# Softmax denominators copied by ScalarE and inverted by VectorE in batches

### What is the reference?

```python
attn = jnp.einsum('bhnd,bhmd->bhnm', fake_quant(q), fake_quant(k)) * scale
attn = jax.nn.softmax(attn, axis=-1)
out = jnp.einsum('bhnm,bhmd->bhnd', attn, fake_quant(v))
out = out.transpose(0, 2, 1, 3).reshape(B, N, C)
oq = fake_quant(out)          # per tensor: needs min and max of out over all 32 images
pw = fake_quant(proj_w, axis=0)
return oq @ pw.T + proj_b
```

### What does the change do?

For images in LATER, ScalarE (`sums`) copies the 16 denominators of a half image from pM to `rden_of`, behind the first exponential of group 0 and of group 2. VectorE (`inverted`) takes the reciprocals of a whole batch in place, in slot 3 two images after the batch's last. VectorE's extremes (`most`, `least`) move from slots 1 and 2 (9 and 10) to 2 and 3 (10 and 11), and wait for the copy (`s_nc`) in place of the transposes. Z moves from slots 4 and 12 to 5 and 13, addq from 5 and 13 to 6 and 14. Z also waits for the copy, and GpSimd's multiplication waits for the inversion (`s_batch` counts three steps per batch). Images in DIRECT keep their reciprocals on VectorE.

```diff
@@ GpSimd, scale_batch
                         pool.wait_ge(s_norm, 2 * BATCHES[b][-1] + 2)
+                        pool.wait_ge(s_batch, 3 * b + 1)
@@ TensorE, Z and the slots
                             pe.wait_ge(s_norm, 2 * n + m - 2)
+                            pe.wait_ge(s_nc, 2 * n + m - 2)
...
-                            if slot == 4:
+                            if slot == 5:
                                 Z(n, 1)
-                            if slot == 12 and n + 1 < B:
+                            if slot == 13 and n + 1 < B:
                                 Z(n + 1, 0)
@@ ScalarE
+                    src = pM[:, :].rearrange("p (u e) -> p u e", e=32)
+
+                    def sums(n, h):
+
+                        act.wait_ge(s_r, 2 * n + h + 1)
+                        k = LATER.index(n)
+                        if k >= 16 and k % 8 == 0:
+
+                            act.wait_ge(s_batch, 3 * (k // 8 - 1))
+                        nc.scalar.copy(rden_of[:, cols_of(n, h)], src[:, :, D]).then_inc(s_nc, 1)
+
-                    def exps(n, g):
-                        for h2 in range(2):
+                    def exps(n, g, halves=range(2)):
+                        for h2 in halves:
...
                     for n in range(B):
-                        exps(n, 0)
+                        exps(n, 0, (0,))
+                        if n - 1 in LATER:
+                            sums(n - 1, 0)
+                        exps(n, 0, (1,))
                         if n > 0:
                             evac(n - 1, 1)
                         exps(n, 1)
-                        exps(n, 2)
+                        exps(n, 2, (0,))
+                        if n - 1 in LATER:
+                            sums(n - 1, 1)
+                        exps(n, 2, (1,))
                         evac(n, 0)
@@ VectorE
                     def denominators(n, h):
                         dve.wait_ge(s_r, 2 * n + h + 1)
-                        o = rden[h][:, :] if n in DIRECT else rden_of[:, cols_of(n, h)]
-                        nc.vector.reciprocal(o, src[:, :, D]).then_inc(s_nc, 1)
+                        nc.vector.reciprocal(rden[h][:, :], src[:, :, D]).then_inc(s_nc, 1)
+
+                    def inverted(b):
+
+                        cols = slice(256 * (b % 2), 256 * (b % 2) + 32 * len(BATCHES[b]))
+                        dve.wait_ge(s_nc, 2 * BATCHES[b][-1] + 2)
+                        nc.vector.reciprocal(rden_of[:, cols], rden_of[:, cols]).then_inc(s_batch, 1)
...
                     def most(n, h):
 
+                        dve.wait_ge(s_nc, 2 * n + h + 1)
                         nc.vector.reduce_max(most_of[:, cols_of(n, h)], src[:, :, 0:D], AXX)
...
-                                if slot in (1, 9):
-                                    denominators(n - 1, h)
-                                    if n - 1 in DIRECT:
+                                if n - 1 in DIRECT:
+                                    if slot in (1, 9):
+                                        denominators(n - 1, h)
                                         norm(n - 1, h)
-                                    else:
+                                    if slot in (2, 10):
+                                        minimum(n - 1, h)
+                                else:
+                                    if slot in (2, 10):
                                         most(n - 1, h)
-                                if slot in (2, 10):
-                                    if n - 1 in DIRECT:
-                                        minimum(n - 1, h)
-                                    else:
+                                    if slot in (3, 11):
                                         least(n - 1, h)
-                            if slot == 5:
+                            if slot == 3:
+                                for b in range(len(BATCHES)):
+                                    if n == BATCHES[b][-1] + 2:
+                                        inverted(b)
+                            if slot == 6:
                                 addq(n, 1)
...
-                            if slot == 13 and n + 1 < B:
+                            if slot == 14 and n + 1 < B:
                                 addq(n + 1, 0)
```

More of the change, by code:

```diff
@@ L756, in head_of, with cols_of @@
                 return HEADS[c]
+            def cols_of(n, h):
+                k = 32 * (LATER.index(n) % 16) + 16 * h
+                return slice(k, k + 16)
             def attn_of(n):
@@ L1138, in _ @@
                     src = pM[:, :].rearrange("p (u e) -> p u e", e=32)
-                    def cols_of(n, h):
-                        k = 32 * (LATER.index(n) % 16) + 16 * h
-                        return slice(k, k + 16)
                     def denominators(n, h):
                         dve.wait_ge(s_r, 2 * n + h + 1)
-                        o = rden[h][:, :] if n in DIRECT else rden_of[:, cols_of(n, h)]
-                        nc.vector.reciprocal(o, src[:, :, D]).then_inc(s_nc, 1)
+                        nc.vector.reciprocal(rden[h][:, :], src[:, :, D]).then_inc(s_nc, 1)
[3 more added lines that the diff above has]
+                        nc.vector.reciprocal(rden_of[:, cols], rden_of[:, cols]).then_inc(s_batch, 1)
                     def norm(n, h):
@@ L1173, in extremes @@
                         k = 2 * len(DIRECT) + b
-                        dve.wait_ge(s_batch, 2 * b + 1)
+                        dve.wait_ge(s_batch, 3 * b + 2)
                         nc.vector.reduce_max(omx[:, k:k + 1], most_of[:, cols], AXX)
-                        dve.wait_ge(s_batch, 2 * b + 2)
+                        dve.wait_ge(s_batch, 3 * b + 3)
                         nc.vector.tensor_reduce(omn[:, k:k + 1], least_of[:, cols], AXX, ALU.min)
```

### What does the profiler show before the change?

How to read it: one execution, slowest core, us unless ns; L and a number is a source line. 1 busy time by engine, 2 the same in 40 slices (tenths; PEclk the granted TensorE clock), 3 DMA queues, 4 the chain that set the end, 5 groups by cost and what they waited for, 6 DMA issues and landing times. The chain is left out here.

```text
span 901.8 us, 19645 instructions; the slowest of 8 cores (892.7 to 901.8 us)
## 1 busy us (share of the span) xinstructions
PE 843.0 (93%) x7453; PEld 542.8 (60%) x7453; DVE 690.6 (77%) x1473; ACT 514.4 (57%) x669; POOL 446.9 (50%) x609
## 2 busy tenths in 40 slices
PE   4999999999978999999999999999998799999996
PEld 4999999788843333333333333333333468888885
DVE  4777656689997899999999999999996534445433
ACT  3545444778710777788888887777777122232221
POOL 4348322476765554467776775555530312322423
PEclk9999999999998999999999999999999988999999
DMA  7855542298652323432332212222100101211221
GB/s 192 222 176 184 201 161 87 96 302 327 260 201 80 117 78 127 135 120 93 127 110 83 77 53 80 83 83 73 56 10 1 48 15 50 63 39 49 82 70 37
DMA packets 30892, 100.32 MB, mean 111 GB/s; under 512 B 4144, under 2 KB 6320, under 8 KB 30672
## 3 DMA queue, kind: packets, MB, share of 16 engines
q1 hardware_dynamic: 30800, 99.08, 33.7%
HBM read 67.54 MB, written 27.33 MB: 105 GB/s over the span
## 5 line engine op out<-in xcount | busy, mean ns | idle before, releaser
L1126 DVE TENSOR_REDUCE neg_max<-pS 128x2 f32<-128x512 f32 x512 | 334.3, 685 | 20.2 <-PE pS L936 6.2
L1070 ACT ACTIVATE probs<-pST,exp_scale 128x1024 f32<-128x1024 f32 x256 | 279.9, 1119 | 103.5 <-PE pST L963 103.3
L997 PE MATMUL pO<-probs,V 128*32 128x256 f32 x2048 | 163.2, 391 | 1.1 <-ACT ot L1077 1.1
L915 PE MATMUL pS<-K,Q 32*128 32x256 bf16 x516 | 100.6, 273 | 8.0 <-DVE neg_max L1126 2.0
L936 PE MATMUL pS<-K 128*128 128x256 bf16 x508 | 98.8, 276 | 9.8 <-DVE neg_max L1126 6.5
L1368 POOL TENSOR_TENSOR prod_lo<-raw,prod_hi 128x512 fp32r<-128x512 f32 x36 | 46.6, 1294 | 123.4 <-ACT prod_hi L1437 123.4
L963 PE MATMUL pST<-qT,K 32*128 32x256 bf16 x1024 | 100.1, 272 | 0.0
L915 PEld LDWEIGHTS pS<-K,Q 32*128 32x128 bf16 x516 | 30.1, 92 | 106.2 <-DVE neg_max L1126 64.9
L277 POOL TENSOR_TENSOR gray_lo<-gray,gray_hi 128x516 fp32r<-128x516 f32 x32 | 41.7, 1303 | 81.7 <-ACT gray_hi L316 81.6
L846 POOL TENSOR_SCALAR neg_max_parts<-neg_max 128x16 bf16<-128x16 f32 x64 | 16.7, 261 | 129.7 <-DVE neg_max L1126 129.7
L1453 ACT ACTIVATE K<-pG 128x512 f32<-128x512 f32 x36 | 21.5, 598 | 103.1 <-PE pG L1536 103.1
(11 more groups left out here) (284 smaller groups left out, 1906.7 us busy)
## 6 DMA issues: line engine op xcount, KB each, us to landing
xin<-x SPq DMA_DIRECT2D x32, 768.0 KB, 4.4
raw<-qkv_scratch SPq DMA_DIRECT2D x32, 768.0 KB, 4.6
qkv_scratch<-qk SPq DMA_DIRECT2D x16, 1024.0 KB, 5.4
qkv_scratch<-vt SPq DMA_DIRECT2D x16, 512.0 KB, 3.6
weight_of_expert<-expert_weights_scratch SPq DMA_DIRECT2D x30, 256.0 KB, 3.2
K<-Q SPq DMA_DIRECT2D x64, 64.0 KB, 2.0
gate_raw<-gate_t SPq DMA_DIRECT2D x4, 576.0 KB, 5.3
up_raw<-up_t SPq DMA_DIRECT2D x4, 576.0 KB, 5.6
```

Source lines behind the costliest of these rows:

```text
L915: return nc.tensor.matmul(pS[c % 2][:, qt, :], Q[r][rows, g, qt * P:qt * P + P], K[r][rows, g, :], start=True, stop=True)
L997: last = nc.tensor.matmul(pO[32 * j:32 * j + 32, g % 2, :], V[r][:, kt, 8 * (g // 2) + 2 * j + g % 2, :], pr_[g % 2][:, j, kt, :], start=( ...
L1070: nc.scalar.activation(pr_[g % 2][:, 2 * h2:2 * h2 + 2, :, :], pST[h2][:, :, :, :], ACT.Exp, scale=esc[:, 0:1]).then_inc(s_exp, 1)
L1126: nc.vector.tensor_reduce(nm[n % 2][:, :, h], pS[c % 2][:, :, :], AXX, ALU.max, negate=True).then_inc(s_red, 1)
```

### How long did it take before?

| | us |
|---|---|
| median of 3 runs (lowest to highest) | 903.64 (899.87 to 913.9) |
| profiled execution, its own time | 903.5 |
| its span on the slowest core (all cores: 892.7 to 901.8) | 901.8 |
| busy TensorE matmul | 843.0 (93%) |
| busy VectorE | 690.6 (77%) |
| busy ScalarE | 514.4 (57%) |
| busy GpSimd | 446.9 (50%) |
| VectorE row maxima of the scores (line 1126), 512 of 685 ns | 334.3 |

### Did it help?

Run time went up by 2.4%.

The kernel with the change takes 930.06 us (median of 4 runs, 922.25 to 935.35) against 903.07 us before (median of 4 runs). The ratio is 1.024, 95% interval 1.0197 to 1.0283: the change makes the kernel about 2.4% slower.

The account below looks back on a forecast made before the run. VectorE was taken to bound attention by a hair, TensorE nearly level. Saving 8.3 us less 1.6 us left 6.7 at best; TensorE taking back about a third left 4.5 us less: 899 us, range 892 to 906.

Parts of the forecast that it names:

- The third term: Attention stage: extremes and transposes, one score unit later, keep their order against each other; the prediction added no time for this.
- the second: VectorE, attention: four inversions of up to 256 columns, at 410 ns each, cost 1.6 us, perhaps more as a division.
- the forecast gain: Whole kernel: about 4.5 us less, from at best 6.7 us saved in the attention stage.
- The gain of the copies: VectorE's queue, images of LATER: 52 reciprocals removed, each holding the queue 0.16 us, 8.3 us in all.
- That TensorE would swallow a third of the gain: Attention: TensorE, 95% busy, should give back something like a third of the 6.7 us, leaving about 4.5 us.
- The feared wait for ScalarE's copies: VectorE's extremes wait for a copy queued behind a 1.11 us exponential: 0.3 us at each of 52, 16 us added, near 913 us.

### Why was the prediction wrong?

The prediction was 899 us, a small gain, and the kernel became about 2.4% slower, mainly because the later slots cost 0.64 us per image. The sum had three terms: VectorE saves 0.16 us at each of 52 reciprocals, four batched inversions cost 1.6 us together, and the moves by one score unit cost nothing, as the extremes and transposes keep their order against each other. Of the 6.7 us left TensorE was to let two thirds through. The third term is the step that failed and made the outcome; the second was too small by far.

- The main cause is the later slots. The kernel before with the extremes, Z and addq moved one score unit later, and nothing else changed, took 921.85 us, ratio 1.0183 (1.014 to 1.0226), and went from 12.62 to 13.26 us per image. With the copies and the inversions kept but everything in its old slot, the kernel took 906.57 us, ratio 1.0019 (0.9992 to 1.0046). The order of extremes and transposes against each other is kept, but not that against TensorE's other work. In slot 12 TensorE has scores to make and then waits for a row maximum; Z(n + 1, 0) stood in this gap. In slot 13 it has a product with V, and Z behind it holds back the scores of slot 14, for which VectorE then waits. Moving this Z and its addq alone, from the old slots, took the distance from 12.41 to 12.80 us, and VectorE's idle time in an image from 0.48 to 0.87 us. The later extremes made the other 0.25 us: with them put back alone the distance was 12.80 instead of 13.05. Little of this is longer waiting (0.87 to 0.93 us idle); some 0.20 us are busy time, as the wait falls into more pieces and an instruction ahead of a stand overlaps with none behind it. That reason is read from the trace and was not tested by itself. Z(n, 1), from slot 4 to 5, made none.
- The batched inversion was sized by a reduction of the same shape, 410 ns. It took 1742 ns for 256 columns, four times as much, and the queue behind it could not hide it: TensorE stood for 1.78 us. On some cores the granted clock fell behind this stand; the image after the first inversion then took 15.42 instead of 13.06 us. With the inversions cut to 16 columns, which leaves the other columns uninverted, the clock stayed at 1.00 on all cores from 450 to 660 us, and the ratio fell from 1.024 to 1.013. The inversions alone undo the gain: with nothing moved, the three images that hold a long one took 7.7 us more on core 0, against 5.5 us from the copies, so the forecast gain would not have come with the old slots either.
- The gain of the copies was sized at 0.16 us for each half image, 0.32 per image. It was 0.21 per image (12.62 to 12.41, and 13.26 to 13.05 with the later slots), 5.5 us over 26 images. The reduction that followed the reciprocal lasted 361 ns behind it and 415 ns without it, and the next row maximum started 0.28 us behind it before and 0.33 us after; so a third of what the reciprocal held (0.05 of 0.16 us) came back. That TensorE would swallow a third of the gain did not show: VectorE's list became 0.32 - 0.10 = 0.22 us shorter per image, and 0.21 arrived. That 52 x 0.16 us less a third is 5.5 us as well is luck: the third was lost in VectorE's queue.
- The feared wait for ScalarE's copies, priced at 913 us, did not come, though the kernel did end on that side. A copy took 165 ns, the profile names no engine that waited for one, and with the extremes one slot earlier, closer to the copies, the distance was the shortest of all.

The account of attention, from the first addq to the last: 398.42 us before and 417.57 with the later slots alone (core 0 of each), so the slots cost 19.2 us; the copies give back 26 x 0.21 = 5.5; the long inversions cost 11.4 on core 2, the slowest core of the change (423.65 with them, 412.29 with them cut). 19.2 - 5.5 + 11.4 = 25.1 us, and 423.65 - 398.42 = 25.2 were measured. The whole span grew by 18.3 us only (901.8 to 920.1), mostly because core 2 reached its first addq 5.7 us earlier than the slowest core of the profile before (285.00 against 290.68).

### What carries over to other kernels?

Where two engines are level, the place of a small piece of work on one of them counts by what it stands behind: ask for each slot whether the engine waits there anyway, and move a filler only into such a gap, even if the order along its own chain of buffers stays the same. Gathering many small operations into one long one on an engine that feeds another through two buffers turned, here, a cost that overlapped into a stand of TensorE; size the long one by the slope of its own operation over columns, not by another operation of the same shape, and ask whether it can be cut into pieces (not tried here). What an instruction held of VectorE's queue here was the difference that its removal made in the starts of the two behind it, not the start of the next alone.

### What did the runs show of the hardware?

VectorE's reciprocal in SBUF (f32) took 241 ns for 16 columns (in the kernel with the inversions cut), 544 for 64 and 1742 for 256 (in the change), so (1742 - 241) / 240 = 6.25 ns per further column, while a reduction of 256 columns in SBUF took 408 ns in all. The Trainium skill, "VectorE: DVE Perf Modes", section "First, the fixed hardware budget", says that the reciprocal is an iterated division with a repeat count of 8. That it is far slower per column than a plain operation agrees with this; an estimate that takes the repeat count as 8 cycles per column, at the 0.96 GHz of the same page, would be 8.3 ns, and the measured 6.25 ns decides.

TensorE's granted clock fell behind a stand of 1.78 us on some cores and not on others with the same stand: on core 2 the product with V behind it took 1.08 us, the clock from 465 to 470 us was 0.50 and its mean from 450 to 475 us 0.86; on core 0 the product took 0.64 us at 1.00. Where the stand was absent, with the inversions cut to 16 columns, no core's clock fell from 450 to 660 us. The Trainium skill, "TensorE: Matmul & The Clock Gate", section "What's actually happening", names two levels, 1.2 GHz after idleness and 2.4 GHz under work; the 0.50 granted on core 2 behind the stand agrees with these levels, while the same stand left core 0 at the upper one.
